# Self-attention on one core: the product with the values moves to the end of TensorE's step, and a row's denominators get a signal of their own

### Which function is being tuned?

```python
scores = jnp.einsum('bhtd,bhsd->bhts', q, k) / SCALE
scores = jnp.where(causal[None, None], scores, NEG_INF)
attn = jax.nn.softmax(scores, axis=-1)
mask = jnp.clip((R + z[:, :, None, None] - dist) / R, 0.0, 1.0)
attn = attn * mask
attn = attn / (attn.sum(axis=-1, keepdims=True) + 1e-08)
out = jnp.einsum('bhts,bhsd->bhtd', attn, v)
```

### What does the change do?

The function that did denominators and numerators together is split in two. The denominators stay where they were; the numerators now come after the unit, at the end of TensorE's step. The copy of a row's denominators out of pD waits for a new semaphore, set by the last product of the denominators, and not for the one set by the numerators. No matmul, tile or buffer is added or removed.

```diff
+        den_made = sem("B_den_made")
...
             def take_den(row):
-                act.wait_ge(mixed, end_of(row) + 1)
+                act.wait_ge(den_made, row + 1)
                 at_least(act, den_packed, 64 * row)
...
-            def mix(f):
+            def mix_den(f):
...
                 for h in range(HPG):
                     cols = slice(h * DH, (h + 1) * DH)
-                    nc.tensor.matmul(pD[cols, w0:], ones[:, :], weighed[h],
-                                     start=not opened, stop=final, tile_position=(0, h * DH))
+                    last = nc.tensor.matmul(pD[cols, w0:], ones[:, :], weighed(f)[h],
+                                            start=not opened, stop=final, tile_position=(0, h * DH))
                     opened = opened or h == HPG - 1
+                if final:
+                    last.then_inc(den_made, 1)
+
+            def mix_num(f):
+                w0 = width(f)
+                row = row_at(f)
+                qb, kb = FLAT[f % STEPS]
+                first, final = kb == 0, kb == NT * (qb + 1) - 1
+                if kb == NT * qb:
+                    pe.wait_ge(v_loaded[qb], 16 * (f // STEPS + 1))
                 if first:
                     at_least(pe, num_out, row)
                 for h in range(HPG):
                     cols = slice(h * DH, (h + 1) * DH)
-                    last = nc.tensor.matmul(pN[cols, w0:], v[:, kb, cols], weighed[h],
+                    last = nc.tensor.matmul(pN[cols, w0:], v[:, kb, cols], weighed(f)[h],
                                             start=first, stop=final, tile_position=(0, h * DH))
                 last.then_inc(mixed, 1)
...
                 if f < ITS * STEPS:
                     scores(f, (0, 1))
-                mix(f - 2)
+                mix_den(f - 2)
                 if (u - 1) % STEPS in ENDS and EARLY < u <= ITS * STEPS:
                     turn(row_at(u - 1))
                 if f < ITS * STEPS:
                     scores(f, (2, 3))
                 if u < ITS * STEPS:
                     unit(u)
+                mix_num(f - 2)
```

More of the change, by code:

```diff
@@ L904, in scores, with weighed @@
                     last.then_inc(score_ready, 1)
-            def mix(f):
+            def weighed(f):
+                return [em_pool[:, f % SLOTS_POOL, h, width(f):] if h < POOL_HEADS else
+                        em_dve[:, f % SLOTS_DVE, h - POOL_HEADS, width(f):] for h in range(HPG)]
+            def mix_den(f):
                 w0 = width(f)
@@ L910, in mix @@
                 first, final = kb == 0, kb == NT * (qb + 1) - 1
-                if kb == NT * qb:
-                    pe.wait_ge(v_loaded[qb], 16 * (it + 1))
                 if first:
@@ L926, in mix @@
                     opened = True
-                weighed = [em_pool[:, f % SLOTS_POOL, h, w0:] if h < POOL_HEADS else em_dve[:, f % SLOTS_DVE, h - POOL_HEADS, w0:]
-                           for h in range(HPG)]
                 pe.wait_ge(masked_pool, f + 1)
```

### Where does the old version spend its time?

One profiled execution on the slowest core, in us unless ns is written; L12 is line 12 of the kernel. 1 busy time (PEld: TensorE's weight loads), 2 busy tenths in 40 slices (PEclk: granted clock), 3 DMA queues, 4 the chain that ended last, 5 costly groups with the idle time before them and its releaser, 6 DMA issues. The chain is left out here.

```text
span 3177.3 us, 49299 instructions
## 1 busy us (share of the span) xinstructions
PE 2894.8 (91%) x18474; PEld 1648.6 (52%) x18474; DVE 1851.5 (58%) x1976; ACT 1132.5 (36%) x2670; POOL 791.7 (25%) x730
## 2 busy tenths in 40 slices
PE   8999699999999999999997899999999788777788
PEld 6877234333333434343433688888887343233345
DVE  4345498889898989888873355555554510000048
ACT  3222355555554555555552333333332101010123
POOL 0000344434343443444343122222221000000013
PEclk9999799999999999999998899999999888887889
DMA  4553867676766666666645211111121879999955
GB/s 173 185 186 133 186 134 162 136 163 144 163 147 137 160 150 144 147 154 132 146 93 155 75 54 63 63 66 66 66 66 60 332 291 421 420 420 421 420 202 163
DMA packets 216188, 555.89 MB, mean 175 GB/s; under 512 B 31599, under 2 KB 66057, under 8 KB 179674
## 3 DMA queue, kind: packets, MB, share of 16 engines
q1 hardware_dynamic: 195225, 442.24, 40.3%
q0 software_dynamic: 13824, 100.67, 16.3%
q10 hardware_dynamic: 6976, 10.75, 1.0%
HBM read 359.87 MB, written 84.14 MB: 140 GB/s over the span
## 5 line engine op out<-in xcount | busy, mean ns | idle before, releaser
L795 ACT ACTIVATE B_e<-B_pS 128x512 f32<-128x512 f32 (+3 forms) x1280 | 614.7, 533 | 616.2 <-PE B_pS L899 338.9
L749 DVE TENSOR_REDUCE mx<-B_pM 128x4 f32<-128x2048 f32 (+2 forms) x299 | 590.0, 1973 | 155.5 <-PE B_pM L885 100.8
L742 DVE SCALAR_TENSOR_TENSOR B_em_dve<-B_mask,B_e 128x1536 f32<-128x1536 f32 (+3 forms) x288 | 554.4, 1925 | 53.3 <-ACT B_e L795 47.2
L899 PE MATMUL B_pS<-B_qs,B_ks 97*128 97x512 f32 (+3 forms) x1280 | 502.8, 445 | 22.2 <-DMA B_qs<-q_hi 11.7
L695 POOL TENSOR_TENSOR B_em_pool<-B_e,B_mask 128x512 f32<-128x512 f32 (+3 forms) x288 | 385.9, 1340 | 509.1 <-ACT B_e L795 450.0
L899 PEld LDWEIGHTS B_pS<-B_qs,B_ks 97*128 97x128 f32 x1280 | 226.2, 191 | 344.1 <-issue 194.4
L933 PE MATMUL B_pD<-B_em_pool,B_ones 128*32 128x512 f32 (+3 forms) x640 | 294.1, 542 | 13.9 <-DVE B_em_dve L742 7.8
L933 PE MATMUL B_pD<-B_em_dve,B_ones 128*32 128x512 f32 (+3 forms) x1920 | 299.3, 543 | 0.0
L940 PE MATMUL B_pN<-B_em_dve,B_v 128*32 128x512 f32 (+3 forms) x1920 | 294.4, 535 | 0.0
L940 PE MATMUL B_pN<-B_em_pool,B_v 128*32 128x512 f32 (+3 forms) x640 | 290.1, 535 | 0.0
L2088 DVE TENSOR_TENSOR E_ug<-E_pT,bT 128x32 f32 x32 | 5.7, 192 | 429.6 <-PE E_pT L2188 429.6
(11 more groups left out here) (302 smaller groups left out, 5091.2 us busy)
## 6 DMA issues: line engine op xcount, KB each, us to landing
ring<-in_L_ffn_e_W_dram SPq DMA_DIRECT2D x124, 1024.0 KB, 21.4
B_e<-B_e POOLq DMA_DIRECT2D x96, 1024.0 KB, 7.8
ring<-in_L_ffn_e_Wg_dram SPq DMA_DIRECT2D x60, 1024.0 KB, 23.6
B_ks<-k_hi SPq DMA_DIRECT2D x64, 256.0 KB, 4.0
B_qs<-q_hi SPq DMA_DIRECT2D x64, 256.0 KB, 4.5
E_xq<-xT_sc ACTq DMA_DIRECT2D x18, 512.0 KB, 10.3
ring<-x_sc SPq DMA_DIRECT2D x36, 256.0 KB, 2.8
qc<-in_x_dram SPq DMA_DIRECT2D x34, 256.0 KB, 2.7
```

The lines of the kernel that those rows point to most:

```text
L742: nc.vector.scalar_tensor_tensor(em_dve[:, f % SLOTS_DVE, :, w0:], mask_of(f, mine), 1.0, e[:, f % SLOTS_E, mine, w0:], ALU.min, ALU.mult) ...
L749: nc.vector.tensor_reduce(mx[:, :, qt, c], pM[:, :, 0:w], AX.X, ALU.max).then_inc(max_taken, 1)
L795: nc.scalar.activation(e[:, f % SLOTS_E, h, w0:], pS[:, h % SBANKS, w0:], ACT.Exp, scale=SCALE).then_inc(exp_ready, 1)
L899: last = nc.tensor.matmul(pS[:, h % SBANKS, w0:], ks[0:ROWS_S, kb // NT, h, kb % NT * P:(kb % NT + 1) * P], qs[0:ROWS_S, qb, h, w0:], star ...
```

### What were the times without the change?

| what | number |
|---|---|
| median of 3 runs | 3185.13 us (3180.74 to 3186.88) |
| profiled execution | 3179.15 us, span 3177.3 us |
| TensorE matmuls busy over the span | 2894.8 us (91%) |
| VectorE busy over the span | 1851.5 us (58%) |
| ScalarE busy over the span | 1132.5 us (36%) |
| scores (L899) on TensorE | first at 340.8 us, last at 1713.3 us; 1280 |
| denominators (L933) on TensorE, idle before them | 13.9 us, of it 7.8 us for VectorE's em_dve |
| transposition of a row's maxima (L868), idle before it for VectorE | 21.1 us, 30 times, between 300 and 1700 us |

### Faster or slower?

New time over old: 1.0052, so slower.

The changed kernel is slower: 3197.85 us in the median of 6 runs (3194.39 to 3199.7) against 3184.46 us in 6 runs of the kernel before (3170.67 to 3186.88), ratio 1.0052 with a 95% interval of 1.0039 to 1.0065. The profiled execution has a span of 3196.8 us, 19.5 us more than before. The scores' first matmul starts at 341.4 us (340.8 before) and the last numerators start at 1734.7 us (1715.4 before), so the attention stage holds 18.7 of the 19.5 us.

A forecast was written before the change was run, and what follows sets the result against it. TensorE was taken to bound the attention stage, its matmuls busy 192 of 200 us. Returned waits of 43 and 8 us less 35 us for borders made a gain of 16 us: 3169 us, range 3130 to 3205.

The forecast's parts named there:

- the wait for the maxima stays: Between unit and transposition: TensorE's wait for the row maxima is unchanged, as the same work lies between; no us in the sum.
- Waits returned: Scores of heads 0 and 1 no longer wait for exponentials: 38 to 48 us over 192 full-width steps, little on the diagonal.
- 8 us of waiting for weighed tiles: Before the denominators: VectorE gets 0.86 us more before its weighed tile is wanted, which may free 7.8 us of waiting.
- The 0.25 us: Difference between score pairs behind the unit (0.98 us) and behind the numerators (0.73 us), bounding the loss per step.
- Price of the borders: Denominators now also end at a score, which starts 0.11 us later: 0.11 x 320 = 35 us added.
- strongest way to the other side: Change of matmul kind costs at both new borders, 70 us against 45 returned: 3210 us; chance of over 0.2% slower 0.27.

### Why was the prediction wrong?

The forecast was a gain of 16 us (3169 us, range 3130 to 3205); measured was a loss of 13.4 us between medians, 0.42%, and 0.52% by the ratio of the runs (0.39 to 0.65). The time lies in the range, the direction is wrong.

**The main cause.** A row's transposition waits for VectorE's maxima, and the numerators used to be done in that wait. Moved behind the unit they leave TensorE idle there (1.30 us instead of 0.44 in one such step) and are then paid in full. In two steps of each of the 8 iterations, where the numerators are 512 wide, the distance from denominators to denominators grew from 6.03 to 7.16 us at one position and from 5.33 to 6.30 at the other: 16.9 us in all. With the numerators put back ahead of the transposition alone, the kernel took 1.0027 of the time before (1.0008 to 1.0046), against 1.0052 and 1.0067 for the full change, and the distance at the first position was 6.02 us again. So the transpositions make half of the loss or somewhat more. With the numerators moved at the transpositions alone, it took 1.0125. With VectorE's reductions halved in both kernels, the first position's step grew by 0.28 us in place of 1.13. The rest of the loss is borders between kinds of matmul in steps that had little waiting to return.

**The step that failed.** The prediction said that the wait for the maxima stays, since the same work lies between unit and transposition, and so put nothing for it into the sum. It counted the work and left out what starts the stretch. The denominators in that step themselves wait for a tile of VectorE, whose next two operations are the last reduction and the row's maximum. TensorE and VectorE are lined up anew at the denominators, and the transposition comes 2.36 us later whatever TensorE has to do; only the work between denominators and transposition counts, and that was the numerators. The measured term is 16.9 us.

**Waits returned.** Said: 0.2 to 0.25 us in 192 full-width steps and little elsewhere, 43 us, and 8 us of waiting for weighed tiles. In a plain full-width step both pairs of scores run without a gap, and unit to denominators fell by 0.33 us, so the mechanism is right and the size per step was taken too small, but fewer steps have it. The 0.25 us was read in a step with a diagonal unit (bf16 products of L885 at 1009.36 us, scores at 1009.57, denominators at 1010.48: 0.91 us for the pair); such a pair now takes 0.66 us, and the borders cost as much: at the three positions of this kind a step took 3.93 to 3.95 us before and takes 3.94 to 3.97. An estimate of all that was returned is 33 us: 15.4 us net in eleven positions, 11 us of borders paid in them (0.13 x 88), and 6 us at those three (0.25 x 24). The wait for weighed tiles hardly moved (7.8 to 6.5 us), and a new one came up, 5.6 us of units waiting for VectorE.

**Price of the borders.** Said: 0.11 us for denominators that end at a score, 35 us in all. That border measured 0.11 us (0.86 to 0.97). But the second new border, unit to numerators, which the prediction put into its strongest way to the other side, is real in some steps: behind a plain unit the numerators start after 0.44 us, no more than a score does that has nothing to wait for, while behind a diagonal unit, which ends with full-array bf16 products, they start 0.33 us after the first of these products (1318.22 to 1318.55), where a score had started after 0.20 (1298.77 to 1298.97). Sixteen positions of 40 have such a unit: an estimate of 0.12 x 128, 15 us, that the sum lacked. The Trainium skill, TensorEngine Tiling (Array Packing), Key Properties, has it that changing the tiling mode drains TensorE. The trace agrees for denominators to score (0.11 us) and not for every change: the second score of a pair starts 0.34 us after the first, and denominators or a unit start 0.33 us after the second, no later, and row-tiled units to column-tiled numerators cost nothing that shows.

**Where the terms fall.** Gains and costs do not fall into the same steps. In an undisturbed iteration eleven full-width positions of the 40 gained, 15.4 us over the eight iterations; 25 others, most of them narrow or with a diagonal unit, paid for borders and had less or no waiting to return, 27.1 us. Late numerators in the eleven alone took 0.9966 of the time before (0.9951 to 0.998). The two sums, with the 16.3 us net of all transpositions, make 28.0 us; the profiled stage grew by 18.7. The 9.3 us between are disturbed steps (late DMA, lower clock), of which the profiled execution of the kernel before had more; they were not taken apart.

**Clock.** The granted clock is no main cause: 0.98 after against 0.99 before in the stretch of 1000 to 1200 us. It does add to the spread from run to run, and with the move made at the transpositions alone it was 0.96 and 0.97 in two such stretches, against 0.99 before. Whether the waits brought it down is not shown.

**Not settled.** Kernels whose TensorE got ahead waited longer for the summed exponentials, 14.4 us in the changed one, 20.1 with the numerators put back at the transpositions, 19.9 with late numerators in eleven positions, 10.1 before. That this is a limit of the DMA's own time was not tried. Nor was VectorE's own new wait for numerators, 46.1 us, removed by itself. And VectorE's lateness at the first wide transposition goes with a stretched weighing, 3.72 us instead of 1.75, beside which two products of GpSimd run; moving these out of the way was not tried.

### What carries over to other kernels?

Before moving a block of work, look for waits that it fills: a wait that shows only 0.44 us of idling may hide 0.86 us of useful work, and the engine that is waited for sets the moment, not the work counted on the waiting side. Ask of each stretch where the two engines were last lined up. And apply a reordering by kind of step: here one rule for all 40 positions lost 0.5%, while the same move in the 11 positions where it returned waiting gained 0.3%.

### What did the runs show of the hardware?

- The price of following one kind of matmul by another is one-sided. Column-tiled products (denominators, numerators) to a full-array score: 0.54 us instead of 0.43. A score to column-tiled products: 0.33 us, as to another score (0.34). Row-tiled units to column-tiled numerators: 0.44 us, as to a score. Full-array bf16 products to column-tiled ones: about 0.12 us more than to a score.
- Behind a transposition with 1.07 us of idling TensorE ran one step at 1.2 GHz, the groups 0.80 to 0.86 us apart instead of 0.43; the distance to the next step's denominators there was 5.96 us instead of 3.96 in the worst iterations. The changed kernel idled 1.30 us at the wide ones and its clock fell less often, so the idling alone does not tell it.
- An engine without idle time is not thereby the limit: in the full-width stretch ahead of the wide transposition VectorE was idle for at most 0.03 us per step in either kernel, yet with its reductions halved the plain steps stayed at 3.93 to 3.94 us. Some of that busy time is stretched operations: one weighing of 1536 columns took 1.74 to 1.76 us alone and 3.72 with two products of GpSimd beside it. In the kernel with halved maxima VectorE's took 1.75 us at that step and GpSimd's 2.43 instead of about 1.57.
